# A decoder layer: the feed-forward's residual remade from the normalised x, cross attention's sums turned by VectorE

## The edit

Four things change together.

- Cross attention's sums are handled as linear attention's are: VectorE turns them out of PSUM in 32 x 32 blocks, divides, and turns the quotient back (`x_div`). TensorE then turns two 128 x 128 tiles for each batch instead of four, and VectorE adds the result to x1 in place. The weights of cross attention are laid out on the host in an order that suits the blocks.
- x2 is no longer turned by TensorE. ScalarE copies the turned xn3 a second time, into the residual tile, and GpSimd multiplies it by sqrt(v + eps) and adds the mean. Mean and deviation are stored to HBM for each group and loaded again, spread over the partitions.
- The residual tile has two halves that alternate by turn.
- The 24 copies of weights to the scratch memory are to start at 62 us and every 5.4 us, not at 12 us and every 3.2 us, by the scheduler's clock.

```diff
-            steady("x_out", b, scalar=33 + 3.5 * b, took=dict(scalar=.55))
+            steady("x_div", b, vector=33 + 3.5 * b, took=dict(vector=2.1))
...
-            put("x2T", 2 * f + p, 0, FF + 900, tensor=0, scalar=0, took=dict(tensor=.44, scalar=.55))
+            for n in range(2):
+                put("res", 2 * f + p, n, FF + 900, gpsimd=0, took=dict(gpsimd=1.4))
+            put("keep_stats", 2 * f + p, 0, FF, sync=0, took=dict(sync=2.2))
+            put("load_stats", 2 * f + p, 0, FF, sync=0, took=dict(sync=3))
...
-    AT |= {("scalar", "copy_weights", j): 12 + 3.2 * j for j in range(NCH)}
+    AT |= {("scalar", "copy_weights", j): 62 + 5.4 * j for j in range(NCH)}
...
+                    elif step == "keep_stats":
+                        eng.wait_ge(ln3_sd, GB * g + GB)
+                        eng.dma_start(st_d[g], mv[:, 2, :, :].rearrange("p b w -> p (b w)")).then_inc(stats_stored, 16)
+                    elif step == "load_stats":
+                        eng.wait_ge(stats_stored, 16 * g + 16)
+                        wait_count(eng, res_done, g)
+                        eng.dma_start(stats3[:, :, :, :].rearrange("p s b w -> p (s b w)"),
+                                      st_d[g].rearrange("s k -> (s k)").partition_broadcast(P)).then_inc(stats_loaded, 16)
...
+                        eng.wait_ge(LN3["rstd"], GB * g + n + 1)
+                        eng.tensor_tensor(mv[:, 2, n:n + 1, 1], ve[:, 2, n:n + 1], rstd[:, 2, n:n + 1], ALU.mult).then_inc(ln3_sd, 1)
+                    elif step == "res":
+                        half = res[:, g // 2 % 2, :, g % 2 * T:(g % 2 + 1) * T].rearrange("p c (b s) -> p c b s", b=GB)
+                        mean, sd = (stats3[:, :, :, w].rearrange("p s b -> p b s") for w in range(2))
...
+                        for c in range(C):
+                            last = eng.tensor_tensor(half[:, c], half[:, c], (sd, mean)[n], (ALU.mult, ALU.add)[n])
...
                         eng.activation(HB[:, 0, 0:C, g % 2 * T:(g % 2 + 1) * T], halves(pbank(step, g)), ACT.Copy).then_inc(in_hi, 1)
...
+                        eng.activation(res[:, g // 2 % 2, :, g % 2 * T:(g % 2 + 1) * T], halves(pbank(step, g)), ACT.Copy).then_inc(res_whole, 1)
...
+                def turn_and_divide(which, bank_, out, out_free, out_turned, g, b):
...
+                    eng.transpose(by_token[:, :, :].rearrange("p (k u) d -> p k u d", u=4),
+                                  bank_[:, :].rearrange("p (u k s) -> p k u s", u=4, s=32)).then_inc(sums_turned[which], 1)
+                    divide(which, by_token, count)
+                    eng.wait_ge(divided[which], count)
+                    wait_count(eng, out_free, count - 1)
+                    eng.transpose(out[:, :, :].rearrange("p c (k s) -> p k c s", s=32),
+                                  o[:, :].rearrange("p (k c d) -> p k c d", c=C, d=32)).then_inc(out_turned, 1)
...
                     elif step == "x_turn":
-                        divide(1, heads(pbank(step, g, n), 0, H, 2 * HD), GB * g + n + 1)
-                        eng.wait_ge(divided[1], GB * g + n + 1)
-                        wait_count(eng, x2T_psum, g - 1)
-                        eng.tensor_tensor(x2[:, g % 2, n, :], x1[:, g % 2, n, :], o[:, 1, :], ALU.add).then_inc(x2_done, 1)
+                        eng.wait_ge(xo_psum, GB * g + n + 1)
+                        eng.tensor_tensor(x1[:, g % 2, n, :], x1[:, g % 2, n, :], pbank(step, g, n)[:, 0:D], ALU.add).then_inc(x2_done, 1)
...
                     elif step == "xn3T":
                         eng.wait_ge(in_hi, g + 1)
+                        eng.wait_ge(res_whole, g + 1)
...
-                    for u in range(4):
-                        mm = eng.transpose(pbank(step, g, b)[:, u * P:(u + 1) * P], sums[:, u, :], ident)
-                    mm.then_inc(sums_turned[1], 1)
+                    for c in range(C):
+                        mm = eng.transpose(pbank(step, g, b)[:, c * P:(c + 1) * P], xoT[:, c, :], ident)
+                    mm.then_inc(xo_psum, 1)
```

More of the change, by code:

```diff
@@ L155, in needs @@
                     before = t("gate", g, 4 * (n - RING) + 3) if n < 2 * RING else t("hidden", g, 4 * (n - 2 * RING) + 3)
-                return [before, *([a("copy_weights", n)] if g == 0 else [])]
+                return [before, *([a("copy_weights", n // RING * RING + RING - 1)] if g == 0 else [])]
             return {"load_x": [t("ln1T", g - 1)], "load_xb": [t("ln2T", g - 1)], "load_ctx": [p("ctx", g - 1)],
                     "keep_k": [a("xk", g)], "keep_v": [a("xv", g)], "load_k": [d("keep_k", g), t("x_scores", g - 1, 1)],
-                    "load_v": [d("keep_v", g), t("x_sums", g - 1, 3)], "keep_x2": [a("x2T", 2 * g + 1)],
+                    "load_v": [d("keep_v", g), t("x_sums", g - 1, 3)], "keep_x2": [p("res", 2 * g + 1, 1)], "keep_stats": [p("x_turn", g, 1)],
+                    "load_stats": [d("keep_stats", g), p("res", g - 1, 1)],
                     "keep_xn": [v("xn3T", 2 * g + 1)], "out": [v("out", g, n)],
@@ L163, in needs @@
             return {"ln1_stats": [v(step, g)], "project": [v(step, g, n)], "x_turn": [v(step, g, n)], "ctx": [a(step, g)],
-                    "bias": [d("load_xb", g)], "gate_rest": [a("gate_round", g, n)]}[step]
+                    "bias": [d("load_xb", g)], "gate_rest": [a("gate_round", g, n)],
+                    "res": [a("xn3T", g), d("load_stats", g), p("gate_rest", f, KH - 1)]}[step]
         if engine == "scalar":
@@ L176, in needs @@
                     "x_exp": [t("x_scores", g, n // 4), t("x_sums", g - (n < NX), (NU + n - NX) % NU // 2)],
-                    "x_out": [t("x_sums", g, 2 * n + 1), t("x_turn", g - (n == 0), (n - 1) % GB)],
-                    "x2T": [t(step, g), d("out", f - 1, 0), d("out", f - 1, 1), *(d("keep_k", k) for k in KEPT)],
-                    "xn3T": [t(step, g), t("hidden", f - 1, 8 * KH - 1)], "copy_weights": [],
+                    "xn3T": [t(step, g), t("hidden", f - 1, 8 * KH - 1), d("out", f - 2, 0), d("out", f - 2, 1), *(d("keep_k", k) for k in KEPT if f == 1)], "copy_weights": [],
                     "gate_round": [v("gated", g, n), t("w3", g - 1, 4 * C - 1)]}[step]
@@ L186, in needs @@
                     "lin_turn": [t("lin_sums", g, 2 * n + 1), a("o_turn", g - (n == 0), (n - 1) % GB)], "o_turn": [a(step, g, n)],
-                    "project": [t(step, g, n), p("bias", g), v("x_turn", g - 2, n)], "ln2": [p("project", g, n)], "ln2T": [a(step, g)],
+                    "project": [t(step, g, n), p("bias", g), v("ln3", g - 2, n)], "ln2": [p("project", g, n)], "ln2T": [a(step, g)],
                     "max_of": [t("max", g, n // 4), v("shift", g - 1, n // 4)], "shift": [v("max_of", g, 4 * n + 3), t(step, g - 1, n)],
-                    "x_turn": [t(step, g, n), t("x2T", g - 2), v("ln3", g - 1, n)], "ln3": [p("x_turn", g, n), t("xn3T", g - 2)], "xn3T": [a(step, g)],
+                    "x_div": [t("x_sums", g, 2 * n + 1), t("x_turn", g - (n == 0), (n - 1) % GB)],
+                    "x_turn": [t(step, g, n), d("keep_stats", g - 1), v("ln3", g - 1, n)], "ln3": [p("x_turn", g, n), t("xn3T", g - 2)], "xn3T": [a(step, g)],
                     "gated": [a("tanh", g, n), t("gate", g, 2 * n + 1)], "gelu_rest": [a("gelu", g, n)],
@@ L205, in needs @@
                 "x_scores": [a("shift", g, n)], "x_sums": [a("x_exp", g, 2 * n + 1), d("load_v", g) if g in KEPT else a("xv", g)],
-                "x_turn": [a("x_out", g, n)], "x2T": [v("x_turn", g, 1)], "xn3T": [v("ln3", g, 1)]}[step]
+                "x_turn": [v("x_div", g, n)], "xn3T": [v("ln3", g, 1)]}[step]
     def order_in_turn(f):
@@ L227, in freed_by @@
         same = {"ln1T": "vector", "v": "vector", "xv": "scalar", "ln2T": "vector", "xq": "scalar", "project": "vector",
-                "shift": "scalar", "x_turn": "vector", "x2T": "scalar", "xn3T": "vector", "q": "vector", "k": "vector", "xk": "scalar"}
+                "shift": "scalar", "x_turn": "vector", "xn3T": "vector", "q": "vector", "k": "vector", "xk": "scalar"}
         if step in same:
@@ L232, in freed_by @@
                              "max": ("vector", "max_of", n), "x_scores": ("scalar", "x_exp", n), "lin_sums": ("vector", "lin_turn", n),
-                             "x_sums": ("scalar", "x_out", n), "w3": ("vector", "out", n)}[step]
+                             "x_sums": ("vector", "x_div", n), "w3": ("vector", "out", n)}[step]
         return engine, reader, g, m
@@ L381, in decoder_layer_program @@
     x2T_d = nc.dram_tensor("x2T_scratch", [D, B * S], F32, kind="Internal").ap()
+    st_d = nc.dram_tensor("stats_scratch", [G, P, GB * 2], F32, kind="Internal").ap()
     xn_d = nc.dram_tensor("xn3T_scratch", [2, D, B * S], F32, kind="Internal").ap()
@@ L424, in decoder_layer_program @@
             xn1T, xn2T, ctxs = (sb(n, [P, 2, C, T], F32R) for n in ("xn1T", "xn2T", "ctxs"))
-            x1, x2, xn3 = (sb(n, [P, 2, GB, D]) for n in ("x1", "x2", "xn3"))
```

(74 more changed lines are left out.)

11 lines of the change are left out of this document (6 added, 5 removed).

## The computation

```python
x = x + linear_attention(layernorm(x)) @ Wo.T + bo      # phi(q) phi(k), causal, divided by its own sum
x = x + cross_attention(layernorm(x), ctx)              # no output projection
n = layernorm(x)                                        # (x - m) / sqrt(v + eps), no scale, no shift
h = silu(n @ w1.T * s1) * (n @ w2.T * s2)
h = gelu(h @ h1.T * s_h1); h = gelu(h @ h2.T * s_h2)
x = x + h @ w3.T * s3
```

## Baseline

| what | before |
|---|---|
| median of 3 executions | 1115.58 us (1114.13 to 1116.88) |
| the profiled execution's own time | 1111.94 us |
| its span | 1109.8 us |
| TensorE matmuls busy | 1065.8 us, 96% |
| VectorE busy | 734.3 us, 66% |
| ScalarE busy | 575.7 us, 52% |
| GpSimd busy | 197.8 us, 18% |
| TensorE idle in the first 120 us | 21.1 us |
| TensorE waited for ScalarE's copy of x2T (L778) | 3.7 us before gates, 2.5 us before a transpose |
| chain that ended last | TensorE 80%, VectorE 9%, DMA 5% |

### Profiler output for the unedited kernel

The page is one execution under the profiler, slowest core; times in us unless marked ns, Lnnn a source line. Parts: engine busy times, 40 slices in busy tenths (PEclk is TensorE's granted clock), DMA queues, the critical chain, the costliest instruction groups (busy, mean ns, idle before and its releaser), DMA issues.

```text
span 1109.8 us, 25129 instructions
## 1 busy us (share of the span) xinstructions
PE 1065.8 (96%) x10026; PEld 886.7 (80%) x10026; DVE 734.3 (66%) x1644; ACT 575.7 (52%) x907; POOL 197.8 (18%) x267
## 2 busy tenths in 40 slices
PE   6898999999899999999999999999999999999997
PEld 5787778878788887888788887888877888788886
DVE  4779998758959689657788555866577544623411
ACT  3344456664484755764444753665437634533431
POOL 3232141101401104100142001420032001300300
PEclk9999999999999999999999999999999999999999
DMA  6896332435343345432533235332363245345542
GB/s 197 306 308 212 117 122 99 125 120 183 131 141 103 115 128 196 139 104 98 190 119 109 85 119 209 133 110 77 105 211 123 82 133 203 131 156 165 195 137 74
DMA packets 68005, 161.19 MB, mean 145 GB/s; under 512 B 7344, under 2 KB 22832, under 8 KB 67888
## 3 DMA queue, kind: packets, MB, share of 16 engines
q1 hardware_dynamic: 64432, 148.03, 40.0%
q10 hardware_dynamic: 3456, 11.54, 3.3%
HBM read 136.47 MB, written 34.60 MB: 154 GB/s over the span
## 4 chain that ended last, share of the span: by engine, by line
PE 80%; DVE 9%; DMA 5%; issue 3%; SPq 1%; ACT 1%; POOL 0%; DVEq 0%; ACTq 0%
PE bank L1200 42%; PE bank L1083 8%; PE bank L1185 5%; PE bank L1220 5%; PE bank L1056 5%; PE bank L1025 4%; PE bank L1040 3%; DMA out_T<-residual 2%; PE bank L1001 2%; PE bank L1030 2%; DVE mx L932 2%; DVE hidden_full L963 1%; PE bank L1065 1%; PE bank L1133 1%; PE bank L1076 1%
## 5 line engine op out<-in xcount | busy, mean ns | idle before, releaser
L1200 PE MATMUL bank<-hidden_a,weight_ring 128*128 128x512 f32 x1024 | 252.8, 396 | 0.0
L1200 PE MATMUL bank<-hidden_b,weight_ring 128*128 128x512 f32 x1024 | 245.7, 393 | 0.3 <-DVE inexact_flag L988 0.3
L1200 PEld LDWEIGHTS bank<-hidden_b,weight_ring 128*128 128x128 f32 x1024 | 188.5, 188 | 39.7 <-issue 0.8
L1200 PEld LDWEIGHTS bank<-hidden_a,weight_ring 128*128 128x128 f32 x1024 | 186.6, 188 | 40.2 <-issue 2.2
L803 ACT ACTIVATE hidden_full<-bank,columns_sb 128x512 f32<-128x512 f32 x128 | 88.3, 690 | 167.5 <-PE bank L1200 166.8
L684 POOL TENSOR_TENSOR hidden_a<-hidden_full,hidden_a 128x512 fp32r<-128x512 f32 x64 | 83.7, 1312 | 322.2 <-ACT hidden_a L798 321.0
L1185 PE MATMUL bank<-hidden_b,weight_ring 128*128 128x512 f32 x512 | 125.7, 395 | 4.1 <-ACT residual L778 3.7
L1185 PEld LDWEIGHTS bank<-hidden_b,weight_ring 128*128 128x128 f32 x512 | 93.6, 188 | 25.3 <-ACT residual L778 4.8
L915 DVE TENSOR_TENSOR att_l<-bank,cst 128x512 f32<-128x512 f32 x128 | 81.6, 681 | 41.2 <-PE bank L1083 39.7
L971 DVE TENSOR_TENSOR hidden_a<-hidden_full,hidden_a 128x512 fp32r<-128x512 f32 x64 | 44.0, 687 | 87.8 <-ACT hidden_a L809 87.6
L971 DVE TENSOR_TENSOR hidden_b<-hidden_full,hidden_b 128x512 fp32r<-128x512 f32 x64 | 43.9, 688 | 78.7 <-ACT hidden_b L809 78.6
(11 more groups left out here) (137 smaller groups left out, 1695.7 us busy)
## 6 DMA issues: line engine op xcount, KB each, us to landing
weight_ring<-weights_scratch SPq DMA_DIRECT2D x160, 512.0 KB, 3.4
weights_scratch<-in_h ACTq DMA_DIRECT2D x16, 512.0 KB, 6.0
xn3T_scratch<-hidden_b SPq DMA_DIRECT2D x16, 512.0 KB, 3.8
weight_bits<-in_h SPq DMA_DIRECT2D x32, 256.0 KB, 3.9
weight_ring<-weights_scratch SPq DMA_DIRECT2D x32, 256.0 KB, 2.7
x_in<-in_x SPq DMA_DIRECT2D x16, 256.0 KB, 2.7
xb<-in_x SPq DMA_DIRECT2D x16, 256.0 KB, 3.1
ctx_in<-in_ctxT SPq DMA_DIRECT2D x16, 256.0 KB, 4.7
```

The source lines that it names most:

```text
L1200: mm = eng.matmul(pbank(step, g, n)[:, :], ring[:, slot, kk * P:(kk + 1) * P], src[:, part, kk, :], start=(kk == 0 and part == 0), stop=(k ...
```

## On the chip

Faster: a run takes 2.6% less time than it did.

The kernel after the change takes 1084.72 us (1083.66 to 1086.11, four executions) against 1114.86 us (1111.3 to 1116.88, four executions) for the kernel before: ratio 0.9738, 95% interval 0.9715 to 0.9761, so 30.1 us less. The profiled executions' spans differ by 1109.8 - 1084.3 = 25.5 us.

What follows compares the result with a forecast made beforehand. TensorE was taken to bound the kernel where the change acts. Sum: 1115.6 - 13 (transposes) - 3 (x2T copy wait) - 3 (late copies) + 4 (VectorE in first groups) = 1100.6 us; predicted 1101 us, range 1089 to 1113 us.

Steps and rivals of the forecast that it cites:

- TensorE bounds the kernel, and each transpose taken away counts in full, 13 us.: Cross attention's sums and x2: 128 transposes vanish, four per 0.41 us, all on TensorE's path, 13 us less.
- Of the 6.2 us that TensorE waited for ScalarE's copy of x2T, 3 us are gain.: At the gates, which no longer stand behind ScalarE's copy of x2T: of 6.2 us waited, 3 us gained.
- Late copies leave the DMA to the first loads, 3 us.: At the start, where TensorE idled 21 us in 120: later weight copies leave more DMA to first loads, 3 us gained.
- VectorE's added work hides where TensorE is at 99%, and gives back 4 us in the first groups.: VectorE gains 32 us of work, hidden at TensorE's 99%; in the first 180 us about five groups lose about 4 us.
- GpSimd's new work fits into its idle time.: GpSimd's new multiplications and additions, some 45 us, fit into its 82% idle time.
- The residual add gets shorter, 667 to about 420 ns.: VectorE's residual add in each batch should fall from 667 ns to nearer 420 ns.
- The strongest way to the other side, SyncE's queue held by the statistics' store and reload.: VectorE starves first groups, statistics hold SyncE's queue ahead of weight ring: TensorE idles 20 us more, 1120 us; slower, 0.08.

## Looking back

### Why the prediction was wrong, and where it was right

The prediction said 1101 us, range 1089 to 1113 us; measured were 1084.72 us, 30.1 us less than before instead of 14.

The main cause of the measured outcome is in two halves. One is the work that left TensorE: with 128 transposes put back into the kernel after, nothing else changed, it took 1099.36 us, 14.6 us more. The other is waits of TensorE that do not hang on the number of transposes: the kernel before with all its transposes, but with late weight copies and with a ScalarE copy into the residual tile that waits for no store to HBM, took 1102.18 us, 12.8 us less (10.9 to 15.6 us by the interval). Together that is 27.4 of 30.1 us; the 2.7 us left are within what the intervals of the single runs leave open.

- *TensorE bounds the kernel, and each transpose taken away counts in full, 13 us.* Right: 14.6 us, 0.114 us for each transpose where the starts in the timeline had given 0.10. The duration in the row of a transpose (277 ns) would have given 35 us. The Trainium skill's page "TensorE: Matmul & The Clock Gate", section "Part 4: PE-mode transpose", has some 275 ns for a bf16 transpose in a kernel; this case's fp32 rows agree with that duration, and the doubled transposes show that a stream of them holds the engine for less than half of it.
- *Of the 6.2 us that TensorE waited for ScalarE's copy of x2T, 3 us are gain.* This term was too small, and it is the first step that failed. With the output leaving from another tile, so that the copy no longer waits for the store, the kernel before took 1107.40 us: 7.4 us less (4.6 to 8.8 us by the interval), about the whole of the listed wait. In that run's trace TensorE's idle time from 130 to 1000 us fell by 4.7 us, which is less than 6.2 us, as other waits grew, and still more than 3 us. In the kernel before, the copy stood in ScalarE's queue until the output of the turn before was in HBM, 14.9 us in all, and everything behind it in that queue stood too. In the kernel after, where the residual tile has two halves, no matmul waits for the copy into it either. On an engine that is 98% busy from 130 to 1000 us there was no reason to take half of the listed wait.
- *Late copies leave the DMA to the first loads, 3 us.* Right in kind and too small, the second failed step. With the copies put back to their early start in the kernel after, it took 1095.54 us, 10.8 us more; the first gate moved from 120.9 to 129.5 us, and TensorE's idle time in the first 130 us rose from 20.4 to 28.3 us. Late copies alone in the kernel before brought only 3.4 us. There the first copy into the residual tile had to wait for the stores of the kept keys, which lie in that tile, and TensorE waited 3.0 us for it. With keys and output in another tile as well, this wait was gone, the first gate came at 123.1 instead of 127.6 us, and the late copies and the moved keys together brought 1107.40 - 1102.18 = 5.2 us. By the times alone 5.2 cannot be told from 3.4 us. The alternating residual tile frees the late copies of that wait, since the keys then lie in the half that is needed only in the second turn; how the rest of the 10.8 us comes about stays open, and no run separates the copies from the first loads of the weight ring that move with them.
- *VectorE's added work hides where TensorE is at 99%, and gives back 4 us in the first groups.* The loss came as forecast, and the third failed step is a gain that the sum put at nothing. In the kernel before with late copies and a residual copy that waits for no store, TensorE idles 16.3 us of the first 130 us, in the kernel after 20.4 us: 4.2 us given back. The size is in part luck: the prediction took 4 us out of the 10 that five groups at 2 us each allow, and gave no row for it. From 130 to 1000 us it idles 9.5 us in the former and 3.9 us in the latter: 5.5 us won. It idles 3.4 to 3.9 us there in all three kernels with the new order of the work, with early copies and with doubled transposes too; whether VectorE's turning, its shorter adds or the order itself brings this is not shown. VectorE's busy time rose by 25.7 us (32 were expected), and TensorE's waits for VectorE in the first 130 us rose from 9.7 us to 12.9 us; waits of 2.4 us for the turned output of cross attention and of 2.8 us for the normalised x are new. The 85 to 88% of VectorE that the prediction gave for the first 180 us hold from 60 to 180 us; over all 180 us VectorE was busy 142.56 us, 79%.
- *GpSimd's new work fits into its idle time.* Right, though its busy time rose by 62.3 us and not by some 45; from 130 to 1000 us no wait of TensorE for GpSimd is listed.
- *The residual add gets shorter, 667 to about 420 ns.* Right, 410 ns. Before, single adds took 424 to 1461 ns with a median of 426; after, with one operand in PSUM, 382 to 423 ns. In the trace of the kernel before, each of the ten adds of 499 ns or more overlapped an addition or subtraction of GpSimd over 512 columns that had begun ahead of it, and ended 0.28 us after this; the other 22 met no instruction of that size. One of the ten, with GpSimd's instruction first:

```profile
814.51 1.29 POOL L684 TENSOR_TENSOR hidden_a<-hidden_full,hidden_a 128x512 fp32r<-128x512 f32 x1 [68.92 <-ACT hidden_a L798]
```

```profile
814.63 1.45 DVE L948 TENSOR_TENSOR x<-x,o 128x256 f32<-128x256 f32 x1
```

In the kernel after, eight adds overlapped such an instruction, over 256 or 512 columns, and took at most 422 ns. That agrees with what the Trainium skill's page "SBUF — State Buffer", section "SBUF: two separate sides", says of the port pair that VectorE and GpSimd share: an operation of VectorE with two SBUF inputs blocks against one of GpSimd that reads SBUF for as long as that runs.
- *The strongest way to the other side, SyncE's queue held by the statistics' store and reload.* It did not come: TensorE's matmuls wait 1.3 us for the weight ring in the whole kernel after.

### What to carry to other kernels

On an engine that is busy 96% of the time, price a removed instruction by the distance of starts in a timeline (0.10 us here, 0.114 us measured), and count a listed wait of that engine nearly in full, first of all one for an engine that itself stands waiting for a store to HBM: freeing one tile from a store brought as much here as 64 transposes fewer. A tile with two tenants (here the kept keys and the residual) ties transfers to compute that have nothing to do with each other; look at who has to leave before a transfer is moved in time. Do not price a moved transfer in the old kernel alone: the late copies brought 3.4 us there and 10.8 us in the new one.

### What the runs showed of the hardware that was not expected

A wait cost TensorE more than its length. In the kernel after it was busy 5.65 of 9 us from 112 to 121 us and had the granted clock at 0.56, near the lower of its two levels (1.2 of 2.4 GHz); the windows (stretch, length, then busy us of PE, PEld, DVE, ACT, POOL, granted clock, DMA share, GB/s):

```profile
100.00:112.00 12.00, 10.20 (x172) 8.90 (x164) 9.22 (x27) 6.26 (x13) 1.68 (x5) 0.88 0.59 164
112.00:121.00 9.00, 5.65 (x49) 4.68 (x49) 8.58 (x25) 1.09 (x2) 1.99 (x5) 0.56 0.55 197
121.00:131.00 10.00, 10.00 (x100) 8.10 (x99) 8.77 (x19) 3.80 (x7) 3.39 (x4) 0.88 0.67 229
131.00:140.00 9.00, 9.00 (x68) 7.15 (x66) 8.82 (x17) 6.32 (x10) 5.33 (x5) 1.00 0.75 219
```

Ahead of the fall it had waited 2.39 us for VectorE, until 112.59 us; the granted clock was 0.56 from 113 to 114 us and 0.50 from there to 123 us, over a second wait of 2.75 us. The 32 matmuls of linear attention's scores at 118.14 us took 2.09 us, and 32 of the same shape, cross attention's, took 1.17 us at 128.49 us. With the late copies alone in the kernel before, the fall came behind a wait of 2.26 us for VectorE, and the low clock lasted over the wait of 2.99 us for the residual copy that followed:

```profile
93.53 1.19 PE L1133 MATMUL bank<-wo,oT 128*128 128x256 f32 x4 [2.26 <-DVE qf L836]
```

```profile
94.00:98.00 4.00, 1.15 (x6) 0.85 (x5) 3.85 (x11) 0.60 (x1) 0.08 (x1) 0.50 0.82 326
98.00:104.00 6.00, 5.86 (x31) 5.80 (x32) 1.74 (x5) 0.87 (x3) 0.66 (x2) 0.53 0.31 91
```

At 98.14 us four matmuls took 1.19 us that take 0.64 us at 95.03 us in the kernel in which the second wait is gone; there the granted clock was 1.00 from 94 to 100 us. Over the first 130 us it was 0.96 in the kernel before and 0.93 in the kernel after.

GpSimd's instructions on 256 columns of the residual took 869 ns in the median, against 1296 ns for a subtraction on 512 columns.
